# Another order of work on five engines in a fused early-fusion kernel: z1's evacuation ahead of xn's making, K's exponentials in the next step, one larger table of powers

**Profiler page.** The page is one execution under the profiler, slowest core; times in us unless marked ns, Lnnn a source line. Parts: engine busy times, 40 slices in busy tenths (PEclk is TensorE's granted clock), DMA queues, the critical chain, the costliest instruction groups (busy, mean ns, idle before and its releaser), DMA issues.

```text
span 846.6 us, 12929 instructions
## 1 busy us (share of the span) xinstructions
PE 617.5 (73%) x4760; PEld 457.0 (54%) x4800; DVE 538.6 (64%) x811; ACT 408.0 (48%) x521; POOL 353.9 (42%) x381
## 2 busy tenths in 40 slices
PE   2238573968879779797797797976976969769653
PEld 1237372746657457475584565754745746548321
DVE  6977786557556666476566764755657647556843
ACT  1735562444456444554464445544644455345442
POOL 0256494675483764945747546022022020220110
PEclk8559695989889899898998998988989889889896
DMA  7920050001110101001000011010000000000000
GB/s 248 411 86 26 2 188 12 14 12 26 26 26 26 22 15 29 21 25 25 25 25 14 23 26 27 26 26 14 26 2 24 13 12 25 12 12 14 13 3 19
DMA packets 29538, 34.28 MB, mean 40 GB/s; under 512 B 18004, under 2 KB 19412, under 8 KB 28604
## 3 DMA queue, kind: packets, MB, share of 16 engines
q1 hardware_dynamic: 28396, 26.17, 10.7%
q10 hardware_dynamic: 1104, 7.60, 2.4%
HBM read 24.07 MB, written 10.96 MB: 41 GB/s over the span
## 4 chain that ended last, share of the span: by engine, by line
DVE 28%; PE 18%; issue 15%; ACT 11%; POOL 10%; POOLq 0%; ACTq 0%; DVEq 0%
PE bank_pair L1171 11%; DVE arena L944 6%; DVE small L948 5%; DVE arena L937 5%; ACT arena L594 3%; DVE arena L926 3%; POOL small L424 3%; POOL small L413 2%; PE bank L1143 2%; PE bank_qk L1181 2%; POOL small L419 2%; ACT arena L587 1%; ACT arena L569 1%; ACT L555 1%; PE bank L1041 1%
## 5 line engine op out<-in xcount | busy, mean ns | idle before, releaser
L1171 PE MATMUL bank_pair<-w1T,arena 128*128 128x512 bf16 x317 | 108.8, 493 | 121.5 <-ACT arena L587 118.7
L1143 PE MATMUL bank_qk<-xT,wqkv_sb 128*128 128x128 f32 x1344 | 164.5, 279 | 0.8 <-ACT xT L546 0.8
L1143 PEld LDWEIGHTS bank_qk<-xT,wqkv_sb 128*128 128x128 f32 x1344 | 159.5, 195 | 10.3 <-issue 10.2
L926 DVE SCALAR_TENSOR_TENSOR arena<-bank_pair,small,arena 128x1024 f32<-128x1024 f32 x42 | 53.9, 1284 | 168.6 <-PE bank_pair L1171 168.6
L1171 PEld LDWEIGHTS bank_pair<-w1T,arena 128*128 128x128 bf16 x336 | 37.7, 118 | 178.7 <-issue 108.9
L413 POOL TENSOR_TENSOR small<-small 128x1 f32<-128x1 f32 x42 | 25.2, 600 | 229.6 <-DVE small L906 148.1
L594 ACT ACTIVATE arena<-arena,small 128x1024 f32<-128x1024 f32 x42 | 49.9, 1234 | 126.5 <-DVE small L955 126.5
L424 POOL TENSOR_TENSOR small<-small 128x1 f32<-128x1 f32 x63 | 34.6, 549 | 176.7 <-DVE small L939 173.4
L1157 PE MATMUL bank<-w2T,arena 128*128 128x512 bf16 x315 | 80.9, 390 | 18.5 <-ACT arena L580 17.9
L1198 PE MATMUL bank<-wout_sb,arena 128*128 128x512 f32 x168 | 82.9, 639 | 13.8 <-DVE arena L896 13.0
L1143 PE MATMUL bank<-xT,wqkv_sb 128*128 128x128 f32 x672 | 84.3, 280 | 0.0
(11 more groups left out here) (159 smaller groups left out, 1173.2 us busy)
## 6 DMA issues: line engine op xcount, KB each, us to landing
h_sb<-token_rows SPq DMA_DIRECT2D x21, 256.0 KB
out_dram<-arena SPq DMA_DIRECT2D x20, 256.0 KB
arena<-in_L_ffn_w_dram SPq DMA_DIRECT2D x1, 4096.0 KB, 17.9
arena<-in_L_ffn_w_dram ACTq DMA_DIRECT2D x1, 4096.0 KB, 16.7
token_rows<-kst SPq DMA_DIRECT2D x16, 256.0 KB, 2.6
wqkv_sb<-in_L_attn_w_qkv_dram SPq DMA_DIRECT2D x1, 3072.0 KB, 25.0
token_rows<-in_txt_dram SPq DMA_DIRECT2D x1, 1232.0 KB
w1T<-in_x_dram SPq DMA_DIRECT2D x1, 1024.0 KB, 5.5
```

Of the source, the lines that this page charges most:

```text
L926: V.scalar_tensor_tensor(g_ff[:, part], pair[:, :], r1, b1_bc[:, part], MULT, ADD).then_inc(gpre_ready, 1)
L1143: ins = nc.tensor.matmul(bank[:, f * P:(f + 1) * P], wqkv_sb[:, k, w0 + f * P:w0 + (f + 1) * P], xT[:, k, :], start=(k == 0), stop=(k == D ...
L1171: ins = nc.tensor.matmul(ps_f[j % 2][:, :], xqT[:, k, :], w1T[:, k, 512 * j:512 * j + 512], start=(k == 0), stop=(k == DC - 1))
```

**Timings so far.**

| what | value |
|---|---|
| median of 3 runs | 846.58 us (845.9 to 848.14) |
| the profiled execution | 848.34 us, span 846.6 us |
| busy TensorE (matmul) | 617.5 us, 73% |
| busy VectorE | 538.6 us, 64% |
| busy ScalarE | 408.0 us, 48% |
| busy GpSimd | 353.9 us, 42% |
| from one scaling of z3 to the next | 34.09 us (404.00 to 438.09) |
| chain of waits | VectorE 28%, TensorE 18%, ScalarE 11%, GpSimd 10%, issue 15% |

**Reference program.**

```python
h = tok(x)                                   # 2 Re sum_n Ct[n] * dA[n]**l : 256 rows per batch, 8 x 256 x 512
h = concatenate([h, txt], axis=1)            # 8 x 333 x 512
h = h + attn(layernorm(h))                   # linear attention with a decaying sum along the tokens
h = h + ffn(layernorm(h))

def attn(x):                                 # H = 16 heads
    q, k, v = split(x @ w_qkv, 3)
    q, k = elu(q) + 1, elu(k) + 1
    running_kv, running_ksum = decay_scan(k * v), decay_scan(k)   # s_t = decay * s_{t-1} + x_t
    den = clip(sum(q * running_ksum, per head), EPS_DEN, None)
    return (q * running_kv / den) @ w_out

def ffn(x):                                  # 512 -> 2048 -> 512
    h = bitlinear(x, w1, b1)                 # x rounded to 8 bits by its row's largest, w to -1, 0, 1
    h = layernorm(gelu(h)) * gamma + beta
    return bitlinear(h, w2, b2)
```

**Patch.**

- ScalarE, in a step: `z1_out` and Q's exponentials come ahead of `norm1_apply`, and `z1_out` comes first. K's exponentials (`exps` with 0) move from the end of a step, ahead of `norm2_apply`, to the beginning of the next, between the two evacuations of z3. `exps` is the function after which the table of the exponentials has to be loaded, since Gelu comes between. `den_out` moves ahead of the second Gelu.
- VectorE, in a step: the statistics of xn (`norm1`) come first; the running sum of K times V comes after the first bias; `divide` comes ahead of `mean3` and `norm3`.
- GpSimd, in a step: `powers` and `numerator` come ahead of the sum of h1 and b2; `deviation2` stands behind one of the two `coefs`, and the second `coefs` at the end.
- TensorE, in a step: `spread` comes ahead of the rest of V's projection, and K's projection is not split around `output_product`.
- Ahead of the loop: one table of powers for pairs 16 to 63 in place of two for 16 to 31 and 32 to 47, and the late table holds 64 pairs in place of 80; w2 is loaded in two halves by another queue, and the work on both weights is put in another order.

```diff
         square_out = arena[:, 1, 3 * FF + D:3 * FF + 3 * D].bitcast(bf16)
         b2_bc = arena[:, 1, 3 * FF + 3 * D:3 * FF + 4 * D]
-        LATE = (PAIRS - 6 * TP)
+        LATE = (PAIRS - 8 * TP)
         late_squares = arena[:, 0, 0:18 * LATE].rearrange("p (r l n) -> p r l n", r=2, l=9)
...
             sp.dma_start(wout_sb[:, :, :], w_out.rearrange("(k p) n -> p k n", p=P)).then_inc(wout_in, 16)

+            def load_w2(d0, d1):
+                sp.dma_start(w2_raw.rearrange("p (d f) -> p d f", d=DC)[:, d0:d1],
+                             w2.rearrange("(d p) f -> p d f", p=P)[:, d0:d1]).then_inc(w2_in, 16)
+            load_w2(0, 2)
+
...
             sp.wait_ge(k_stored, 16)
             load_h(0, 0)
+            load_w2(2, 4)
             step(-2, 0, True)
...
                     coefs(4, 0, 0)
                     coefs(4, 0, 1)
+                if more:
+                    if is_static(s) and s == 2:
+                        pool.wait_ge(tables_ready, 1)
+                    powers(s + POOL_LEAD, 1 - half, 0)
+                if has(s, 1):
+                    numerator(s + 1)
+                if more:
+                    powers(s + POOL_LEAD, 1 - half, 1)
+                if has(s, 0):
+                    rstd(s, ve3, ve3_ready, rstd3, rstd3_ready)
+                if more:
+                    coefs(s + POOL_LEAD, 1 - half, 0)
+                if has(s, 1):
+                    deviation2(s + 1)
                 if has(s, 0):
...
                     nc.gpsimd.tensor_tensor(h1[:, half, :], h1[:, half, :], b2_bc, ADD).then_inc(h1b_ready, 1)
                 if more:
-                    if is_static(s) and s == 1:
-                        pool.wait_ge(tables_ready, 2)
-                    powers(s + POOL_LEAD, 1 - half, 0)
-                if has(s, 1):
-                    numerator(s + 1)
-                if more:
-                    powers(s + POOL_LEAD, 1 - half, 1)
-                if has(s, 0):
-                    rstd(s, ve3, ve3_ready, rstd3, rstd3_ready)
-                if has(s, 1):
-                    deviation2(s + 1)
-                if more:
-                    coefs(s + POOL_LEAD, 1 - half, 0)
                     coefs(s + POOL_LEAD, 1 - half, 1)
...
             coefs(3, 1, 0)
             coefs(3, 1, 1)
-            pool.wait_ge(tables_ready, 1)
             powers(4, 0, 0)
...

                 raw, sem_in, unused = ((w1_raw, w1_in, abs_out1), (w2_raw, w2_in, abs_out2))[i]
-                if j == 0:
-                    act.wait_ge(sem_in, 16)
+                if j == 0 or (i == 1 and j == 2):
+                    act.wait_ge(sem_in, 16 + 8 * j * i)
                 if i or j:
...
                     z3_out(s - 1, 0)
                 if has(s, 1):
-                    exps(s + 1, (1,))
+                    exps(s + 1, (0,))
                 if has(s, -1):
                     z3_out(s - 1, 1)
+                if has(s, 0):
+                    z1_out(s)
+                if has(s, 1):
+                    exps(s + 1, (1,))
                 if has(s, 2):
                     norm1_apply(s + 2, half)
-                if has(s, 0):
-                    z1_out(s)
                 if rows:
...
                 if has(s, 0):
                     gelu(s, 0)
+                if has(s, 1):
+                    den_out(s + 1)
                 if has(s, 1) and has(s, 2):
...
                 if has(s, 0):
                     gelu(s, 1)
-                if has(s, 1):
-                    den_out(s + 1)
-                if has(s, 0):
                     square3_of(s)
                     z3_in(s)
-                if has(s, 2):
-                    exps(s + 2, (0,))
                 if has(s, 1):
...
             for j in range(4):
                 w_sum(0, j)
-            act.wait_ge(wqkv_in, 16)
-            act.dma_start(w2_raw.rearrange("p (d f) -> p d f", d=DC),
-                          w2.rearrange("(d p) f -> p d f", p=P)).then_inc(w2_in, 16)
             for j in range(3):
...
             rows_out(0)
             w_rescale(0, 3)
-            norm1_apply(0, 0)
-            w_evacuate(0, 0)
-            xT_out(0)
-            w_evacuate(0, 1)
             w_sum(1, 0)
             w_sum(1, 1)
+            norm1_apply(0, 0)
+            xT_out(0)
+            w_evacuate(0, 0)
+            w_evacuate(0, 1)
+            w_sum(1, 2)
+            w_sum(1, 3)
             exps(0, (0,))
             w_evacuate(0, 2)
             w_evacuate(0, 3)
-            w_sum(1, 2)
             exps(0, (1,))
-            w_sum(1, 3)
             rows_out(1)
...
             norm1_apply(1, 1)
             xT_out(1)
-            nc.scalar.activation(late_squares, squares[:, :, :, 6 * TP:PAIRS], ACT.Copy).then_inc(squares_out, 1)
-            for j in range(3):
+            nc.scalar.activation(late_squares, squares[:, :, :, 8 * TP:PAIRS], ACT.Copy).then_inc(squares_out, 1)
+            for j in range(4):
                 w_rescale(1, j)
             norm2_apply(0, 0)
-            w_rescale(1, 3)
-            act.wait_ge(tables_ready, 1)
             w_evacuate(1, 0)
             w_evacuate(1, 1)
             spread_vector(b1_bc, b1, FF, bc_in)
-            exps(1, (0,))
             w_evacuate(1, 2)
...

             def step(s, half, rows):
+                if has(s, 2):
+                    norm1(s + 2, half)
                 if has(s, 1):
                     key_map(s + 1)
                     running_sum(s + 1, 1)
-                    key_value(s + 1)
-                if has(s, 2):
-                    norm1(s + 2, half)
-                if has(s, 1):
-                    running_sum(s + 1, 0)
                     query_map(s + 1)
                     query_sum(s + 1)
+                    key_value(s + 1)
                 if has(s, 0):
                     bias1(s, 0)
+                if has(s, 1):
+                    running_sum(s + 1, 0)
+                    invert(s + 1)
+                if has(s, 0):
                     bias1(s, 1)
-                if has(s, 1):
-                    invert(s + 1)
                 if has(s, -1):
                     residual2(s - 1, 1 - half)
+                if has(s, 1):
+                    divide(s + 1)
                 if has(s, 0):
                     mean3(s)
                     norm3(s)
-                if has(s, 1):
-                    divide(s + 1)
-                if has(s, 0):
                     affine3(s)
...
             ternary(0, 0)
             norm1(0, 0)
-            tables(2 * TP, 4 * TP, second_tables)
+            ternary(0, 1)
+            tables(2 * TP, 8 * TP, second_tables)

...
             link(V.memset(kx_first, 0.0))

-            ternary(0, 1)
+            scale_of(1)
             key_map(0)
...
             key_value(0)
             running_sum(0, 0)
-            scale_of(1)
+            norm1(1, 1)
             invert(0)
-            norm1(1, 1)
-            tables(4 * TP, 6 * TP, tables_ready)
             divide(0)
-            for j in range(3):
+            for j in range(4):
                 ternary(1, j)
             residual1(0, 0)
             norm2(0, 0)
-            ternary(1, 3)
             scale1(0)
             dve.wait_ge(squares_out, 1)
-            tables(6 * TP, PAIRS, tables_ready, late_squares, 6 * TP, late_work)
+            tables(8 * TP, PAIRS, tables_ready, late_squares, 8 * TP, late_work)
             all_steps(dve, step)
...
                 if has(s, -1):
                     second_product(s, (3,))
+                if has(s, 1):
+                    spread(s + 1)
                 if has(s, 2):
                     project(s + 2, "v", range(1, DC))
                 if has(s, 1):
-                    spread(s + 1)
-                if has(s, 2):
-                    project(s + 2, "k", range(0, 2))
-                if has(s, 1):
                     output_product(s + 1)
                 if has(s, 2):
-                    project(s + 2, "k", range(2, DC))
+                    project(s + 2, "k")
                     project(s + 2, "q", range(0, 2))
...
             project(0, "k")
             w_transpose(0, range(2, 4))
+            w_total(1)
             project(0, "q")
             rows_mm(1, 1)
             project(0, "v")
-            w_total(1)
+            w_transpose(0, range(4, 8))

             head_sums(0)
-            w_transpose(0, range(4, 8))
             spread(0)
             transpose_xn(1)
             output_product(0)
```

More of the change, by code:

```diff
@@ L462, in step @@
                     rstd(s, ve3, ve3_ready, rstd3, rstd3_ready)
+                if more:
+                    coefs(s + POOL_LEAD, 1 - half, 0)
                 if has(s, 1):
                     deviation2(s + 1)
+                if has(s, 0):
+                    pool.wait_ge(xc_ready, s + 1)
+                    if is_static(s):
+                        pool.wait_ge(b2_in, 16)
+                    nc.gpsimd.tensor_tensor(h1[:, half, :], h1[:, half, :], b2_bc, ADD).then_inc(h1b_ready, 1)
                 if more:
```

(15 more changed lines are left out.)

**Forecast.** It saw no engine full in the loop, a ring of waits through all engines, with ScalarE the bound where the change acts. 847 less 86 for 19 steps and 6 ahead of the loop gave 755 us, range 735 to 782.

**After the run.** The kernel now needs 15.6% less time.

The changed kernel takes 715.17 us (median, 714.45 to 716.54) beside 847.33 us for the kernel before: a ratio of 0.844, 95% interval 0.842 to 0.846, or 132 us less.

The account below looks back on a forecast made before the run.

Parts of the forecast that it names:

- The wait: Before the first feed-forward product: z1's evacuation stands behind xn on ScalarE, TensorE idles 5.98 us; product would start 5.9 us earlier.
- The lever: ScalarE's order in a step: z1's evacuation goes ahead of xn, which arrives about when the product's first half ends.
- The size of a step: Loop steps: 4.5 us net of 5.9, TensorE's own work being up to 29.4 us a step; 86 us over 19 steps.
- The table load and K's exponentials: ScalarE, moved behind norm2's apply: z1 ready up to 2 us earlier, little of it counted because TensorE has its own queue.
- The preparations: Ahead of the loop: late table of 64 pairs, not 80, gives 4 us; one merged table saves fixed costs; 6 us in all.
- The last two steps: End of the loop: these steps gain nothing, since only 19 steps have an xn.

**Why the prediction named the right wait and missed the time.**

The main cause is that TensorE no longer waits for xn, neither ahead of the first feed-forward product nor in the middle of it. Two new orders bring this about. VectorE makes xn's statistics at the head of a step (K times V comes later for it), and ScalarE evacuates z1 ahead of xn. With both put back in the changed kernel it took 832.07 us in place of 715.17, a loss of 117 of the 132 us won. VectorE's order is the larger part: with z1's evacuation still behind xn, the early statistics alone make 85 us (832.07 to 747.11), and ScalarE's order makes the other 32 (747.11 to 715.17). TensorE's wait ahead of the product was 89.1 us over 16 steps in the kernel before, 76.1 us over 18 steps with both put back, and 33.6 us over 16 with ScalarE's order alone put back; in the changed loop all that it waits for xn is 1.2 us.

- **The wait: right.** The prediction said that the first product waited 6 us a step for an evacuation that stood behind xn, and would start about 5.9 us earlier. From the scaling of z3 (the input of the second feed-forward product) to that product it was 15.9 us and is now 9.3.
- **The lever: half right.** The prediction counted on ScalarE's order and took xn to come by the end of the product's first half, since only one GpSimd product stood ahead of it. Xn does come then (in the traced step it is made by 360.11, and the first half ends at 360.02), but for another reason: VectorE's statistics end 5.0 us earlier in a step, while GpSimd takes 1.1 us longer to hand them on. VectorE's new order had no term in the prediction. ScalarE's order alone, made in the kernel before, gave 816.97 us, 31 of the 132: TensorE then waited 3.45 us for xn between the halves of the product. Undone alone in the changed kernel it cost 32 us (747.11), so it is worth about the same with late statistics and with early ones; putting the statistics back as well cost another 85 us.
- **The size of a step: wrong, and this is the step that failed.** Of 5.9 us the prediction kept 4.5, since TensorE's work, 617.5 us over 21 tiles, seemed to need 29.4 us a step. That floor wasn't one. It held the preparations, and it held products at a reduced clock. In the changed loop TensorE works 26.89 us in a step with rows and 24.55 in one without, at a granted clock of 1.00, where it was 27.87 and 26.77 at 0.95 and 0.90. Steps fell by 5.4 us (34.09 to 28.74) and 7.8 us (34.15 to 26.33), not by 4.5 each, and the loop by 118 us from the first scaling of z3 to the last. The prediction had 86 us for 19 steps, 81 for the 18 that lie between these two scalings. These 18 fell by some 36 us more than that, 25 of them in the eight steps without rows, which a floor averaged over all tiles could not show.
- **The clock: a term that was missing.** The kernel before, given 22 useless products in each wait so that TensorE didn't idle, took 814.28 us: 33.5 us faster with more work. So removing the wait gives back time twice, once as the wait and once as the clock behind it. The early statistics show it too: with z1's evacuation behind xn in both kernels they took 42 us from TensorE's wait (76.1 to 33.6), the loop's granted clock rose from 0.90 to 0.99, and the kernel won 85 us. The 36 us by which the loop's gain was undersized are about the size of the 33.5; that they are the same microseconds was not shown.
- **The table load and K's exponentials: small, as said, but not nothing.** They were counted as 2 us a step of which little would show. Put back alone in the changed kernel they cost 15 us (730.24), 0.8 us in each of 19 steps.
- **The preparations: half the size, and mostly by the wrong term.** 6 us were predicted, 4 of them from a late table that is a fifth smaller. With the old preparations alone the changed kernel took 726.67 us, so they give 11.5. The smaller table itself took 21.0 us against 20.4; in the traces it gave nothing, and what it ends earlier comes from its beginning 13.4 us earlier. One merged table in place of two saves VectorE 6.4 us (13.4 us against 9.4 and 10.4), where the prediction had put 2; which of the new preparations made the rest was not run.
- **The last two steps: right.** They have no xn, and their lengths are 26.2 and 27.1 us after 26.7 and 27.0.

**What to carry to other kernels.**

Don't take an engine's busy time as a floor before looking at the clock it was granted. Here the wait also lengthened the busy time behind it, so removing the wait moved the floor. When an order is changed to get an operation out from behind a late one, look for the next place where the late one is waited for; here it stood in the middle of the same product. Then ask why the late operation is late, and follow the wait back through the engines: here ScalarE waited for GpSimd and GpSimd for VectorE, and making the statistics early on VectorE was worth 85 us beside 32 for the order. Cheap fillers in a wait tell what the clock alone is worth, without touching the wait.

**What the runs showed of the hardware.**

TensorE's granted clock fell after its waits. In the kernel before, 5.98 us of idling were followed by a stretch at 0.84 on average. With both orders put back, 4.29 us were followed by 8.0 us at 0.50, which is 1.2 of 2.4 GHz, and in the same step the engine was back at 0.97 on average from 478 us on. The kernel whose wait was filled with products, with 1.17 us idle, had 1.00. By that run the cost in the kernel before is 33.5 of 848 us. The Trainium skill, "TensorE: Matmul & The Clock Gate" (What's actually happening), says that the gate has only two states, half and full rate, and falls to half when the engine idles; the stretch at 0.50 and the steps at 1.00 agree, and means such as 0.84 are then mixtures.

VectorE and GpSimd got in each other's way. The timeline of the changed kernel in a step with rows, where GpSimd works on coefficients while VectorE scales y:

```profile
342.88 1.06 POOL L407 TENSOR_TENSOR kprod<-coef,tab 128x512 f32 x1
342.94 3.15 DVE L943 SCALAR_TENSOR_TENSOR arena<-arena,small 128x2048 f32<-128x2048 f32 x1 [1.60 <-POOL small L430]
...
343.91 3.11 POOL L408 TENSOR_TENSOR kprod<-coef,tab 128x512 f32 x1
```

and in a step without rows:

```profile
561.82 2.35 DVE L943 SCALAR_TENSOR_TENSOR arena<-arena,small 128x2048 f32<-128x2048 f32 x1 [0.66 <-POOL small L430]
```

The same operation takes 3.15 us beside GpSimd and 2.35 us alone, and GpSimd's next product takes 3.11 us where the one ahead of it took 1.06. VectorE's wait ahead of it is 1.60 us in place of 0.66. These 1.7 us lie ahead of the next scaling of z3, and a step with rows is still 2.4 us longer than one without. How much of that they cause was not shown, since TensorE's own work is 2.3 us longer in such a step too (26.89 against 24.55). The Trainium skill, "SBUF — State Buffer" (Who interferes with whom), says that a VectorE instruction with two SBUF inputs contends with a GpSimd instruction that reads SBUF, and that such contention is an exclusive lock; that fits these rows, in which VectorE's time is longer by about what GpSimd's first product still had to run, and GpSimd's next one ends only after VectorE's.
